# Output projection of a conv/selective-scan block: a wait for each channel tile of the gated product in place of one wait for all four

**Profiler page.** The page is one execution under the profiler, slowest core; times in us unless marked ns, Lnnn a source line. Parts: engine busy times, 40 slices in busy tenths (PEclk is TensorE's granted clock), DMA queues, the critical chain, the costliest instruction groups (busy, mean ns, idle before and its releaser), DMA issues. The chain is left out here.

```text
span 1481.9 us, 16040 instructions
## 1 busy us (share of the span) xinstructions
PE 1241.9 (84%) x5453; PEld 633.5 (43%) x5453; DVE 812.3 (55%) x1193; ACT 714.2 (48%) x977; POOL 427.7 (29%) x451
## 2 busy tenths in 40 slices
PE   1785557899889898988989898988989888997997
PEld 0342433445345453545344454545445443553443
DVE  5855665556573746555573746655664543454233
ACT  3354444445663277245663277245654454425324
POOL 0062613304611082203711082205520162105200
PEclk9876768999999999999999999999999998997998
DMA  6116352201831055201831056302830073201002
GB/s 249 59 50 215 110 158 54 57 29 65 282 73 46 1 190 188 79 5 49 275 90 48 0 186 191 85 0 70 289 72 33 12 257 75 65 29 58 29 1 85
DMA packets 83168, 144.81 MB, mean 98 GB/s; under 512 B 25504, under 2 KB 58288, under 8 KB 80944
## 3 DMA queue, kind: packets, MB, share of 16 engines
q1 hardware_dynamic: 69392, 109.46, 23.4%
q0 software_dynamic: 12288, 34.68, 7.2%
q10 hardware_dynamic: 1440, 0.05, 0.1%
HBM read 92.19 MB, written 51.98 MB: 97 GB/s over the span
## 5 line engine op out<-in xcount | busy, mean ns | idle before, releaser
L804 PE MATMUL c_ps<-u_xs,out_w 128*128 128x512 f32 x512 | 234.9, 614 | 40.1 <-DVE u_xs L1499 40.1
L628 PE MATMUL c_ps<-xn,in_w 128*128 128x512 f16 x448 | 171.8, 383 | 23.2 <-ACT gr L1036 21.3
L1055 ACT ACTIVATE gr<-c_ps,out_b 128x512 f32<-128x512 f32 x64 | 44.0, 687 | 279.1 <-PE c_ps L804 279.1
L629 PE MATMUL c_ps<-xn,in_w 128*128 128x512 f16 x448 | 171.6, 383 | 0.0
L630 PE MATMUL c_ps<-xn,in_w 128*128 128x512 f16 x448 | 171.4, 383 | 0.0
L804 PEld LDWEIGHTS c_ps<-u_xs,out_w 128*128 128x128 f32 x512 | 99.2, 197 | 161.7 <-issue 127.0
L1687 POOL DMA_INDIRECT rows<-rows_sb,idx_a x128 | 153.6, 1200 | 33.1 <-issue 28.4
L1628 POOL DMA_INDIRECT yg<-y_rows,idx_c x128 | 148.2, 1158 | 37.8 <-issue 36.8
L628 PE MATMUL a_ps<-decay,in_w 128*128 128x512 f16 x256 | 101.5, 396 | 33.4 <-ACT u_xs L974 18.0
L1607 POOL TENSOR_TENSOR rs<-gv,cst 128x4 f32<-128x4 f32 (+1 forms) x11 | 15.0, 1363 | 391.7 <-DVE gv L1289 391.7
L1658 POOL TENSOR_TENSOR w_own<-w_end,cst 128x256 f32<-128x256 f32 x16 | 10.0, 622 | 391.7 <-DVE w_end L1436 391.7
(11 more groups left out here) (214 smaller groups left out, 2341.1 us busy)
## 6 DMA issues: line engine op xcount, KB each, us to landing
xp<-rows SPq DMA_DIRECT2D x16, 1092.0 KB, 7.5
xa<-in_x SPq DMA_DIRECT2D x8, 2048.0 KB, 9.7
y_rows<-xp SPq DMA_DIRECT2D x16, 1024.0 KB, 4.6
x<-in_x SPq DMA_DIRECT2D x28, 512.0 KB, 4.8
rows_sb<-c_rows SPq DMA_DIRECT2D x56, 256.0 KB, 4.8
out<-x SPq DMA_DIRECT2D x28, 512.0 KB, 3.0
xn<-in_in_w SPq DMA_DIRECT2D x1, 2048.0 KB, 7.7
rows<-rows_sb,idx_a POOLq DMA_INDIRECT x128, 3.0
```

The costliest lines, as they stand in the source:

```text
L628: nc.tensor.matmul(out, w[:, 0, kt, cols], hi[kt], start=kt == 0, stop=False)
L629: nc.tensor.matmul(out, w[:, 0, kt, cols], lo[kt], start=False, stop=False)
L804: mm = nc.tensor.matmul(c_ps[c_bank(c, use)][:, :], out_w[:, kt, m * P:(m + 1) * P], u[:, kt, :], start=kt == 0, stop=kt == KT - 1)
L1055: nc.scalar.activation(rt[:, m % 2, :], c_ps[c_bank(c, use)][:, :], ACT.Silu, bias=out_b[:, m:m + 1]).then_inc(c_out[c_bank(c, use)], 1)
```

**Starting point.**

- median of 3 runs: 1485.81 us (1484.0 to 1493.23)
- profiled execution: 1483.71 us
- its span: 1481.9 us
- TensorE matmul busy: 1241.9 us (84%)
- VectorE busy: 812.3 us (55%)
- ScalarE busy: 714.2 us (48%)
- GpSimd busy: 427.7 us (29%)
- mean granted TensorE clock: 0.934 of full speed
- output projection's matmuls (L804), 512 records: 234.9 us busy, 40.1 us idle before them

**Task.**

```python
# x: (8, 512, 32, 32) float32; two residual blocks, each behind a group norm without affine
xz = silu(einsum('oc,bchw->bohw', in_proj_w, x) + in_proj_b)        # in_proj_w: (1536, 512)
x_ssm, res, gate = split(xz, 3, axis=1)
xf = silu(depthwise_conv3(x_ssm over 1024 tokens) + dw_b)
# two heads: permute tokens, selective scan with 8 states, permute back
y = y_h.reshape(Bsz, 512, H, W)
y = y * silu(gate) + res                                            # the gated product
out = silu(einsum('oc,bchw->bohw', out_proj_w, y) + out_proj_b)     # out_proj_w: (512, 512)
x = x + out
x = x + (einsum('oi,nihw->nohw', weight, gn(x)) + bias)
```

**Change tried.** TensorE's one wait ahead of each output tile, for all four channel tiles of `u` of the half, is taken out. In its place stands a wait ahead of each of the four matmuls, for the channel tile that this matmul reads. It comes behind the wait for the PSUM bank. The order of all instructions stays.

```diff
                     m = slot - KT
                     use = n * C_PERN + C_OUT + m
-                    pe.wait_ge(s_u, (c * NN + n + 1) * KT * 2)
                     after(pe, *c_free(c, use))
                     for kt in range(KT):
+                        pe.wait_ge(s_u, ((c * NN + n) * KT + kt + 1) * 2)
                         mm = nc.tensor.matmul(c_ps[c_bank(c, use)][:, :], out_w[:, kt, m * P:(m + 1) * P], u[:, kt, :],
                                               start=kt == 0, stop=kt == KT - 1)
                     mm.then_inc(c_ready, 1)
```

**Effect.** New time over old: 0.9734, so faster.

The changed kernel takes 1445.78 us (median of 4 runs, 1443.14 to 1449.08) against 1485.77 us for the kernel before (median of 4 runs as well): a ratio of 0.9734, 95% interval 0.9712 to 0.9757, so 40.0 us or 2.7% faster. The forecast was 1436 us with a range of 1418 to 1460 us: right in direction and inside the range, 10 us too hopeful.

The account below looks back on a forecast made before the run. TensorE, 84% busy, was taken to bound the kernel. 40 us of wait plus 15 to 27 of slow matmuls, less 4 to 8 of hole left, is 47 to 63 us; taken as 50: 1436 us, range 1418 to 1460.

Parts of the forecast that it names:

- first term: Ahead of the output projection, TensorE's 40 us of wait in 16 halves would go, less 4 to 8 us of hole left.
- TensorE bounds the kernel where the change acts, and stands idle behind VectorE: TensorE, 84% busy, stands still ahead of the output projection for VectorE's last gated-product tile, 40.1 us in 16 halves.
- the standstill of 2.78 us takes three quarters of 3.43 us almost exactly: Three of the first output tile's four matmuls, 2.57 us, fit TensorE's 2.78 us hole; some 0.2 us stays.
- 15 to 27 us of slow matmuls behind the standstill: In the output projection, the clock falls in the hole, costing 15 to 27 us; most should go once filled.
- The upper figure: Slow matmuls of the first output tiles: 1.7 us in each half would be 27 us.
- The lower figure: Slow matmuls of the output projection: 234.9 us busy against 219.5 us at steady rate gives at least 15 us.
- what follows shifts along, with a little given back: Later VectorE and ScalarE work shifts along; a little may return where VectorE sets the pace or a gather has not landed.
- the added waits break the stream of matmuls: In the output projection, 192 added waits each exposing 0.43 us cost 83 us, ending at 1519 us; chance of slower 0.02.

**Why the forecast was right in direction and 10 us too large.**

**The main cause of the 40.0 us: TensorE puts three matmuls of the first output tile into a standstill in which it had waited for the last channel tile of the gated product, in each of 16 halves.** Before, it stood still for 40.1 us in 16 waits; after, 3.7 us are left, in two of them. In a usual half (512 tokens of one image) the time from TensorE's last other matmul to ScalarE's start on the first output tile fell by 2.64 us, from 6.50 to 3.86 us, and 3 of 4 matmuls of a tile that takes 3.43 us are 2.57 us. With one matmul let ahead instead of three, the same stretch fell from 6.50 to 5.58 us, about one matmul's 0.86 us, and the kernel took 1467.5 us against 1487.0 us. With the hole filled by matmuls whose result is thrown away, it stayed at 6.44 us and the kernel took 1483.7 us (ratio 0.9979, 0.9953 to 1.0005). So it is the work moved that counts, by its own length, and not that the engine is kept busy. The forecast's first term, 40 us of wait less 4 to 8 us that stay, had this mechanism and this size: 4.6 us are left ahead of the line.

**That TensorE bounds the kernel where the change acts, and stands idle behind VectorE: right.** What ended the standstill was VectorE's queue, where two scan instructions (3.70 and 1.23 us) stand ahead of the last tile's multiply and add. With the second of them put behind these two, in the kernel before, TensorE's wait fell from 2.78 to 1.50 us in the half looked at, and the kernel took 1466.5 us against 1488.4 us.

**That the standstill of 2.78 us takes three quarters of 3.43 us almost exactly, and little is left: right.** About 0.4 us remain in a usual half: 3.86 us, and 3.48 us in the changed kernel when VectorE's last tile was made to come earlier, by the scan instruction put behind it. That also is why the two edits do not add up: alone they win 40 and 22 us, together 43 us (1488.4 to 1445.5 us). They empty the same standstill. The two longest, of 4.1 us, keep 1.9 us each, for the PSUM bank that ScalarE frees.

**That 15 to 27 us of slow matmuls behind the standstill should go: wrong, and this is the step that made the forecast too large.** In the kernel before, the slow clock cost the first tiles 8.9 us, in 4 of 16 halves. After the change 1.7 us are left, in one half, so 7.2 us went; the output projection's busy time fell by 234.9 - 228.7 = 6.2 us. With 7 us in place of 15 to 27, the forecast's own sum is 39 to 43 us, and 40.0 us were measured. Two errors lie in the term.

- The upper figure took 1.7 us per half from a half in which the first tile had taken 5.44 us, for all 16. In a usual half the matmuls start at 779.46 and ScalarE at 783.19, 3.73 us.
- The lower figure took 234.9 us of busy time against 16 x 4 x 3.43 = 219.5 us and called the difference slow clock. Read group by group, 6.4 of these 15.3 us are none. The line's records stand in 28 unbroken groups, and in the trace each group is 0.17 us longer than its records' pace makes it (8 records 3.60 us, where their pace gives 3.43 us), because the last record's 592 ns are counted whole: 4.8 us together. A start behind a standstill counts 0.1 us more (16 records 7.13 against 7.03 us): 1.6 us in 16 halves. The slow groups are four: 6.44 and 6.72 us for 8 records against 3.70 us, 8.82 against 7.13 us for 16, and 15.47 against 14.00 us for 32, which is 8.9 us.

With the standstill filled by discarded matmuls in 12 halves, none of these 12 had a slow first tile, and the line had 227.4 us. So the slow clock behind the standstill is real, and avoided by filling it; it was 9 us of an execution and not 15 to 27.

These are the stretches of the kernel before that show the slow kind and, below, the usual kind: each time the standstill and then the first output tile (stretch in us, its length; busy us of PE, PEld, DVE, ACT and POOL; granted clock, DMA share, GB/s):

```profile
659.80:662.30 2.50, 0.00 (x0) 0.00 (x1) 2.25 (x3) 0.43 (x1) 0.00 (x0) 0.92 0.00 0
662.30:667.30 5.00, 5.00 (x8) 2.26 (x9) 0.00 (x0) 0.00 (x0) 0.00 (x0) 0.70 0.00 0
...
776.90:779.50 2.60, 0.04 (x1) 0.05 (x1) 2.24 (x3) 0.43 (x1) 1.99 (x3) 1.00 0.33 95
779.50:783.00 3.50, 3.50 (x9) 1.59 (x10) 0.00 (x0) 0.00 (x0) 2.58 (x4) 1.00 0.33 102
```

TensorE stood still for equally long ahead of both, but the granted clock over the next microseconds is 0.70 in one, a mixture of the half and the full level, and 1.00 in the other. The Trainium skill's page "TensorE: Matmul & The Clock Gate", Part 1, says that the gate knows two levels, 1.2 and 2.4 GHz, by how busy TensorE has been, and that where it switches varies from run to run. The trace agrees: records of 592 ns and of up to 1222 ns, and in the kernel that kept the order of work and only had waits added, other halves ran slow.

**That what follows shifts along, with a little given back: right.** The 16 stretches gained 43.9 us and the spans differ by 38.0 us. The forecast looked for what is given back on VectorE and in a gather. Of VectorE there is some: TensorE's wait for the scan's multiply (L1466) rose from 10.6 to 12.4 us. Of the gather there is none (11.7 us of wait before, 11.0 after). The larger part was in neither place: it is slow clock elsewhere. TensorE's busy time outside the output projection rose from 1007.0 to 1010.0 us for the same matmuls. In one place, behind a standstill of 1.96 us that both kernels have, the next 4.3 us ran at a granted clock of 1.00 before and 0.60 after, and the way to the next output projection took 1.6 us longer. Added up over each whole trace in steps of 1 us, TensorE's busy time times what the granted clock lacked of full speed is 68.9 us before and 65.5 us after, an estimate of what the slow clock cost: 3.4 us less in all, where the first output tiles alone have 7.2 us less. So by this estimate about 4 of the 5.9 us are slow clock elsewhere. Whether the change makes it fall there, or it is one execution's luck, was not tested; the mean granted clock of the four runs (0.933 to 0.936) lies within that of the kernel before (0.927 to 0.939 in 19 runs).

**That the added waits break the stream of matmuls, the strongest way to a loss: rightly held unlikely.** With a wait of the same kind added ahead of each matmul and nothing moved, the kernel took 1488.2 us, a ratio of 1.0007 (0.9969 to 1.0044), and a tile took 3.74 us to ScalarE against 3.73 us. The change adds 192 waits, and the page of after counts 16076 instructions against 16040, only 36 more: most of the waits are no instructions of their own.

**What to carry to other kernels.**

When an accumulation waits for several inputs that another engine makes one after the other, wait for each ahead of the matmul that reads it. In this kernel it won about the smaller of the standstill and the length of the matmuls that can go ahead, once for each group that meets the standstill; where the PSUM bank was not free either, that wait stayed (1.9 us). Before sizing a side effect such as a slow clock from a timeline, read the same stretch in several repetitions, and do not take busy time less pace times count for its size: the ends of groups are in it too. A slow stretch avoided in one place can turn up in another, so read the sum over the trace. Two edits that empty the same standstill are not to be added up.

**What the runs showed of the hardware that was not expected.**

After standstills of the same length in the same place of the program, the clock fell in some halves and not in others. In the kernel before, ten halves have a standstill of 2.50 to 2.78 us, and two of them ran slow behind it; with waits added and nothing moved, it was four of ten (2.50 to 2.92 us), none of them the same. The two standstills of 4.1 us were followed by a slow tile in both kernels, those of 0.8 and 1.7 us in neither. Yet after the change one of two standstills of 1.87 us was followed by a slow tile (granted clock 0.68 over the next 5.4 us), so the length alone does not tell. A fall cost the first output tile 1.5 to 1.7 us in the three halves shown (5.21, 5.31 and 5.44 us to ScalarE against 3.73 us), and 2.7 to 3.0 us behind the standstills of 4.1 us.

The kernel before varies from 1479.67 to 1494.33 us in 19 runs, and its mean granted clock goes with it: the two fastest runs have 0.939 and the two slowest 0.927. A clock lower by 0.012 over 1242 us of busy time is about 15 us, an estimate, and the two ends lie 14.7 us apart.

A wait on a semaphore that stands high enough already, with a value from the loop's register, ahead of each float32 matmul of 0.86 us, showed no price.
